# A third place for raw adjacency, tiles laid out anew, turns written out, and the start's low parts moved to VectorE in a two-layer graph network

### Which function is being tuned?

```python
def L0(x, a, kernel):
    out = relu(einsum('bnf,fd->bnd', einsum('bnm,bmf->bnf', a, x), kernel))
    mask = (sum((x != 0), axis=-1, keepdims=True) > 0)
    return out * mask

def L1(x, adj, Wq_w, Wq_b, Wk_w, Wk_b, Wv_w, Wv_b):
    query = x @ Wq_w.T + Wq_b
    keyt = x @ Wk_w.T + Wk_b
    value = x @ Wv_w.T + Wv_b
    weight = adj * exp(einsum('bqd,bkd->bqk', query, keyt))
    weight = weight / sum(weight, axis=2, keepdims=True)
    return einsum('bqk,bkd->bqd', weight, value)

x = layernorm(x + L0(x, adj, L0_kernel))
x = layernorm(x + L1(x, adj, ...))
```

### Which lines change?

Raw adjacency has three places (`RING`) in place of two, and the loads of graph m + 2 wait for the weights of graph m - 1; exp is written into wgt, which takes the room of expo. The tiles are allocated in another order, and wv_h and wv_l get rows of 512 elements, so that the tiles used by large instructions start at multiples of their row lengths. All turns are written out. Graph 0's x is loaded by ScalarE's queue. Graph 1's x_l and four adj_l are made on VectorE; in later turns GpSimd makes three adj_l ahead of the deviations and of x_l. The biases' fold comes behind the transposes of x1 of graph 0, and the wait for it moves from y to v and to ScalarE's y_h. The extra column of the value weights is copied straight into wv_h and wv_l.

```diff
-        adj = sbuf("adj", [P, 2, BLOCKS, NODES])
+        adj = sbuf("adj", [P, RING, BLOCKS, NODES])
@@ sync, turn
-                if exists(i, m) and exists(i, m + 2):
+                if exists(m) and exists(m + 2):
                     for k in range(BLOCKS):
-                        reach(sp, wgt_out, i, m, 4, k + 1)
-                        load_adj(i, m + 2, k)
+                        reach(sp, wgt_out, m - 1, 4, k + 1)
+                        load_adj(m + 2, k)
+                    reach(sp, r_out, m, 2, 2)
+                    load_x(m + 2)
@@ tensor, turn
                     if is_first(m):
                         pe.wait_ge(wqkh_out, 1)
                         pe.wait_ge(wqkl_out, 1)
                         pe.wait_ge(wvc_out, 1)
+                    make_y(m)
+                    if is_first(m):
                         pe.wait_ge(bias_out, 1)
-                    make_y(i, m)
...
-                    if is_first(i, m + 1):
-                        fold_biases()
-                        make_t(i, m + 2, 1, (0, 1))
-                        pe.wait_ge(id_in, 16)
-                    make_x1t(i, m + 1, 0)
...
-                    make_x1t(i, m + 1, 1)
...
-                if is_first(i, m + 1):
-                    make_t(i, m + 2, 1, (2, 3))
+                if is_first(m + 1):
+                    make_t(m + 2, 1)
+                    pe.wait_ge(id_in, 16)
+                    make_x1t(m + 1, 0)
+                    make_x1t(m + 1, 1)
+
+                    fold_biases()
@@ scalar, turn (new order)
+                if is_first(m + 1):
+                    split_x(m + 2)
+                    for k in range(BLOCKS):
+                        split_adj(m + 2, k)
+                    act.wait_ge(fold_mm, 1)
+                    nc.scalar.activation(wqk_h[:, :, :], ...)
+                    sum_x(m + 1, (2, 3))
+                    act.wait_ge(wv_in, 16)
+                    nc.scalar.activation(wv_h[:, :, 0:FEATURES], wv_f[:, :, :], ACT.Copy).then_inc(wvh_out, 1)
                 if now:
+                    if later:
+                        split_adj(m + 2, 0)
+                        split_adj(m + 2, 1)
+                    if is_first(m):
+                        act.wait_ge(bias_out, 1)
                     for fo in range(CHUNKS):
...
+                    if later:
+                        split_adj(m + 2, 2)
+                        split_x(m + 2)
@@ vector, turn
+                if is_first(m + 1):
+                    reach(dve, xh_out, m + 2, 1, 0)
+                    nc.vector.tensor_tensor(x_l[:, :, :], xin[:, 1], as32(x_h[:, :, :]),
+                                            ALU.subtract).then_inc(x1l_out, 1)
+                    for k in range(BLOCKS):
+                        reach(dve, adjh_out, m + 2, 4, k + 1)
                         nc.vector.tensor_tensor(adj_l[:, k, :], adj[:, 1, k, :], as32(adj_h[:, k, :]),
                                                 ALU.subtract).then_inc(adj1l_out, 1)
...
-                if later:
-                    split_t(i, m + 2, 0)
                 if is_first(m + 1):
                     ... wqk_l, then the extra column into wv_h and wv_l (wvc_out) ...
+                elif later:
+                    split_t(m + 2, 0)
                 if after:
                     ... x1t_l ...
+                if is_first(m + 1):
+                    ... bqbk, y_bias (bias_out), wv_l ...
+                    split_t(m + 2, 0)
@@ gpsimd, turn, behind x1b
+                if loads:
+                    split_adj(m + 2, (0, 1, 2))
+                if exists(m - 1):
+                    if not is_last(m - 1):
+                        find_deviation(m - 1, 0)
+                    find_deviation(m - 1, 1)
+                if loads:
+                    split_x(m + 2)
+                    split_adj(m + 2, (3,))
+                if exists(m + 1):
+                    find_first_deviation(m + 1, 0)
+                    find_first_deviation(m + 1, 1)
```

More of the change, by code:

```diff
@@ L58, in build @@
         x_abs = sbuf("x_abs", [P, BLOCKS, FEATURES])
+        wv_h = sbuf("wv_h", [P, CHUNKS, BANK], f32r)
+        wv_l = sbuf("wv_l", [P, CHUNKS, BANK], f32r)
+        w0_h = sbuf("w0_h", [P, CHUNKS, FEATURES], f32r)
+        w0_l = sbuf("w0_l", [P, CHUNKS, FEATURES], f32r)
+        wqk_h = sbuf("wqk_h", [P, CHUNKS, FEATURES], f32r)
+        wqk_l = sbuf("wqk_l", [P, CHUNKS, FEATURES], f32r)
+        w0_f = sbuf("w0_f", [P, CHUNKS, FEATURES])
+        wk_f = sbuf("wk_f", [P, CHUNKS, FEATURES])
+        warm = sbuf("warm", [P, HALF], f32r)
+        ident = sbuf("ident", [P, P])
+        v_h = sbuf("v_h", [P, BLOCKS, VCOLS], f32r)
+        v_l = sbuf("v_l", [P, BLOCKS, VCOLS], f32r)
+        c_key = sbuf("c_key", [P, BLOCKS])
         x_sum = sbuf("x_sum", [P, BLOCKS])
@@ L72, in build @@
         shift2 = sbuf("shift2", [P, BLOCKS])
[L74 to L77, removed]
         wq_f = sbuf("wq_f", [P, CHUNKS, VCOLS])
[L79 to L84, removed]
+        wv_f = sbuf("wv_f", [P, CHUNKS, FEATURES])
         bqr = sbuf("bqr", [P, CHUNKS, P])
@@ L106, in build @@
         x0_in = [sem(f"x0_in{k}") for k in range(BLOCKS)]
-        adj_in = [[sem(f"adj_in{k}_{p}") for p in range(2)] for k in range(BLOCKS)]
+        adj_in = [[sem(f"adj_in{k}_{p}") for p in range(RING)] for k in range(BLOCKS)]
         stored = [sem("stored0"), sem("stored1")]
@@ L136, in build, with reach, reach_dma, exists @@
         norm_out, norm_out_dve = sem("norm_out"), sem("norm_out_dve")
[L138 to L176, removed]
+        def reach(engine, semaphore, m, each, nth):
+            if m * each + nth > 0:
+                engine.wait_ge(semaphore, m * each + nth)
+        def reach_dma(engine, by_turn, m, earlier=0):
+            value = 16 * (m // len(by_turn) + 1 - earlier)
+            if value > 0:
+                engine.wait_ge(by_turn[m % len(by_turn)], value)
+        def exists(m):
+            return 0 <= m < GRAPHS
+        def is_first(m):
+            return m == 0
+        def is_last(m):
+            return m == GRAPHS - 1
+        def each_turn(turn):
+            for m in range(-2, GRAPHS + 1):
+                turn(m)
+        def graph(dram, m):
+            return dram[bass.ds(m, 1), :, :].rearrange("g p n -> (g p) n")
         def passes(high, low, moving_high, moving_low):
@@ L228, in turn @@
                     else:
-                        reach(sp, norm_out, i, m - 1, 2, 2)
-                        sp.dma_start(graph(out, i, m - 1), yout[:, (m - 1) % 2].rearrange("p k f -> p (k f)")
+                        reach(sp, norm_out, m - 1, 2, 2)
+                        sp.dma_start(graph(out, m - 1), yout[:, (m - 1) % 2].rearrange("p k f -> p (k f)")
                                      ).then_inc(stored[(m - 1) % 2], 16)
-                if exists(i, m + 1) and exists(i, m + 3):
-                    reach(sp, r_out, i, m + 1, 2, 2)
-                    if is_first(i, m + 1):
-                        sp.wait_ge(xsum_out, 1)
-                    load_x(i, m + 3)
-                if is_last(i, m):
+                if is_last(m):
                     sp.wait_ge(norm_out, 2 * GRAPHS - 1)
                     store_last(0, (0, 1))
-            each_turn(sp, turn)
+            each_turn(turn)
             sp.wait_ge(stored[0], 16 * GRAPHS // 2)
@@ L300, in make_v @@
                     for n, (st, mv, c) in enumerate(low_last(x1t_h, x1t_l, wv_h, wv_l)):
-                        last = nc.tensor.matmul(psum[:, V_BANK[k], 0:VCOLS], st[:, c, rows], mv[:, c, :],
+                        last = nc.tensor.matmul(psum[:, V_BANK[k], 0:VCOLS], st[:, c, rows], mv[:, c, 0:VCOLS],
                                                 start=(n == 0), stop=(n == 3 * CHUNKS - 1))
@@ L335, in make_first_t, with make_t, make_o @@
                             last.then_inc(t_mm, 1)
-            def make_t(i, m, f, blocks=range(BLOCKS)):
+            def make_t(m, f):
                 if f == 0:
[L339 to L343, removed]
+                    reach(pe, xh_out, m, 1, 0)
+                    if m == 1:
+                        pe.wait_ge(x1l_out, 1)
+                    else:
+                        reach(pe, xl_out, m, 1, -1)
+                    reach(pe, exp_out, m - 2, 4, 4)
+                for k in range(BLOCKS):
                     if f == 0:
-                        reach(pe, adjh_out, i, m, 4, k + 1)
-                        if isinstance(i, int) and i + m == 1 and k < 2:
+                        reach(pe, adjh_out, m, 4, k + 1)
+                        if m == 1:
                             pe.wait_ge(adj1l_out, k + 1)
                         else:
-                            reach(pe, adjl_out, i, m, 4, k + 1 - HEAD_BLOCKS)
+                            reach(pe, adjl_out, m - 2, 4, k + 1)
                     last = add_to_t(f, k)
-                if k == BLOCKS - 1:
-                    last.then_inc(t_mm, 1)
-            def make_o(i, m):
+                last.then_inc(t_mm, 1)
+            def make_o(m):
```

(166 more changed lines are left out.)

287 lines of the change are left out of this document (116 added, 171 removed).

### What did one profiled run look like?

One profiled execution on the slowest core, in us unless ns is written; L12 is line 12 of the kernel. 1 busy time (PEld: TensorE's weight loads), 2 busy tenths in 40 slices (PEclk: granted clock), 3 DMA queues, 4 the chain that ended last, 5 costly groups with the idle time before them and its releaser, 6 DMA issues.

```text
span 444.1 us, 8141 instructions
## 1 busy us (share of the span) xinstructions
PE 431.2 (97%) x2669; PEld 384.4 (87%) x2669; DVE 349.3 (79%) x912; ACT 281.0 (63%) x565; POOL 199.2 (45%) x163
## 2 busy tenths in 40 slices
PE   8989999999999999999999999999999999999893
PEld 7779889898988989899898988989898898989783
DVE  3767688796987969698796978879697896968775
ACT  5576466676665767566676756666676566756363
POOL 3743636353373535537343563635347353541211
PEclk9999999999999999999999999999999999999997
DMA  7412105031230502213050220404123050310102
GB/s 237 176 49 97 48 23 167 1 132 60 72 120 0 189 0 94 94 50 139 0 175 14 94 95 23 166 0 142 47 82 106 4 187 1 102 41 2 47 1 95
DMA packets 15716, 35.26 MB, mean 79 GB/s; under 512 B 1744, under 2 KB 3024, under 8 KB 15696
## 3 DMA queue, kind: packets, MB, share of 16 engines
q1 hardware_dynamic: 15696, 35.01, 23.3%
HBM read 26.61 MB, written 8.39 MB: 79 GB/s over the span
## 4 chain that ended last, share of the span: by engine, by line
PE 86%; DVE 5%; POOL 2%; issue 2%; ACT 1%; DMA 1%; DVEq 1%; POOLq 0%
PE psum L322 19%; PE psum L315 18%; PE psum L380 18%; PE psum L301 10%; PE psum L364 8%; PE psum L273 6%; PE psum L277 3%; PE psum L391 3%; POOL adj_l L770 1%; DMA adj<-in_adj_t 1%; DVE adj_l L653 1%; DVE u L603 1%; DVE r L697 1%; DVE x1t_l L745 1%; POOL x_l L764 1%
## 5 line engine op out<-in xcount | busy, mean ns | idle before, releaser
L770 POOL TENSOR_TENSOR adj_l<-adj,adj_h 128x512 fp32r<-128x512 f32 x58 | 75.3, 1309 | 84.7 <-ACT adj_h L471 84.7
L776 POOL TENSOR_TENSOR rstd<-var,neg_half 128x2 f32<-128x2 f32 x32 | 21.7, 696 | 113.3 <-DVE var L620 113.3
L380 PE MATMUL psum<-v_l,wgt_h 128*128 128x258 f32 x256 | 72.5, 283 | 0.0
L380 PE MATMUL psum<-v_h,wgt_h 128*128 128x258 f32 x256 | 72.5, 283 | 0.0
L380 PE MATMUL psum<-v_h,wgt_l 128*128 128x258 f32 x256 | 72.2, 282 | 0.0
L537 ACT ACTIVATE expo<-psum,c_key 128x512 f32<-128x512 f32 x64 | 43.8, 684 | 24.2 <-PE psum L315 23.4
L590 DVE TENSOR_TENSOR t_l<-psum,t_h 128x512 fp32r<-128x512 f32 x32 | 22.1, 691 | 45.6 <-ACT t_h L475 45.6
L322 PE MATMUL psum<-adj_h,x_h 128*128 128x512 f32 x128 | 52.8, 412 | 1.3 <-DVE adj_l L653 1.0
L322 PE MATMUL psum<-adj_h,x_l 128*128 128x512 f32 x128 | 50.4, 394 | 0.0
L322 PE MATMUL psum<-adj_l,x_h 128*128 128x512 f32 x128 | 50.1, 392 | 0.0
L315 PE MATMUL psum<-x1t_h,y_h 128*128 128x512 f32 x128 | 49.9, 390 | 0.0
(11 more groups left out here) (85 smaller groups left out, 1142.1 us busy)
## 6 DMA issues: line engine op xcount, KB each, us to landing
adj<-in_adj_t SPq DMA_DIRECT2D x64, 256.0 KB, 3.4
xin<-in_x SPq DMA_DIRECT2D x15, 512.0 KB, 3.8
out<-yout SPq DMA_DIRECT2D x15, 512.0 KB, 2.9
xin<-in_x SPq DMA_DIRECT2D x4, 128.0 KB, 4.4
wq_f<-in_wq_bq SPq DMA_DIRECT2D x1, 258.0 KB, 5.8
wv_f<-in_wv_t SPq DMA_DIRECT2D x1, 258.0 KB, 6.3
w_f<-in_w SPq DMA_DIRECT2D x1, 256.0 KB, 5.3
wk_f<-in_wk SPq DMA_DIRECT2D x1, 256.0 KB, 5.6
```

Of the source, the lines that this page charges most:

```text
L380: last = nc.tensor.matmul(psum[:, Q_BANK[q], 0:VCOLS], st[:, k, q * P:(q + 1) * P], mv[:, k, :], start=(k == 0 and n == 0), stop=(k == BLO ...
L770: nc.gpsimd.tensor_tensor(adj_l[:, k, :], adj[:, m % 2, k, :], as32(adj_h[:, k, :]), ALU.subtract).then_inc(adjl_out, 1)
```

### How fast was the old version?

| what | before |
|---|---|
| median of three runs | 446.61 us |
| the profiled execution, its time | 445.88 us |
| the profiled execution, its span | 444.1 us |
| TensorE busy | 431.2 us (97%) |
| VectorE busy | 349.3 us (79%) |
| ScalarE busy | 281.0 us (63%) |
| GpSimd busy | 199.2 us (45%) |
| TensorE's share of the chain that ended last | 86% |
| TensorE busy in 0 to 10, 10 to 20, 20 to 30 us | 8.19, 8.98, 8.57 us |

### What was predicted before the run?

TensorE was taken to bound the kernel, with only the start open: 2.4 us gained there, some 0.6 us given back in turn 0, stated net 1.9 us; likeliest 444.7 us, range 443.2 to 447.4.

### Faster or slower?

Change in run time: -1.5%.

The kernel takes 439.88 us (median of four runs, 439.44 to 441.08), against 446.84 us before on the same chip: a ratio of 0.9848, with a 95% interval of 0.9831 to 0.9865. It is 7 us faster; the forecast was 2 us.

What follows compares the result with a forecast made beforehand.

Steps and rivals of the forecast that it cites:

- The step that failed: Turns 1 and later: TensorE busy for all 26.3 us, so loop removal, third adjacency place or shorter VectorE work gain nothing.
- The start, put at 2.4 us: Before turn 0: moving graph 1's low parts to VectorE and reordering behind x1 start turn 0 near 25.9, 2.4 us earlier.
- Both terms: Start: graph 1's low parts all on VectorE, r 0.9 us earlier; new order behind x1, together 2.4 us.
- The start's transfers: Start: the DMA queues were priced at nothing.
- The 0.6 us to be given back in turn 0: Turn 0: ScalarE's x_sum, t_h and two adj_h ahead of y_h may make the scores wait some 0.6 us.
- The way to a slower kernel: GpSimd's x_l ends later, delaying attention's last wgt_l 0.25 us in each of 14 turns: about 448.3 us; slower 0.12.
- The tail, said to be unchanged: End of the kernel: no change in time was claimed.

### Why was the prediction wrong?

The direction was right and the size was not: the kernel became 7 us faster (0.9848) where 2 us were forecast. The main cause of the measured outcome is the order in which ScalarE and GpSimd make the adjacency's high and low parts for graph m + 2. With that order alone put back, the kernel took 442.85 us in place of 439.88, and its turns 1 to 13 gave back 3.06 us of the 3.80 they had gained. The second is the start, which became 2.85 us shorter counted from the first product of the real work.

**The step that failed: that TensorE is busy in all of a turn, so that nothing in the change can shorten one.** A turn shrank from 26.34 to 26.04 us, 3.80 us over thirteen turns. The window's busy time was read as work. A 512-wide product is recorded with 0.39 us and starts 0.23 us after the one before, so a late product can hide in the overlap, and the held one is itself drawn longer (0.50 us). In the kernel before, the twelve products of t's first half (adjacency by x) took 2.86 to 2.92 us in turns 1 to 13, once 3.18, but 2.75 us in turn 0; and in each of those thirteen turns the tenth product started 0.05 to 0.15 us after GpSimd's fourth adj_l ended. All of this stood in the trace of before. The new order has that adj_l ready 3.9 us ahead of t. It needs the raw adjacency earlier: with two places the load for graph m + 2 waits for the weights of graph m, which are made late in the same turn, and the third place lifts that. But with the third place, the written-out turns and the layout kept and only the old order put back, t's first half was at 2.91 to 2.95 us again, twice near 3.17, and a turn at 26.28 us. So it holds that neither the loop's removal nor the third place shortens a turn by itself.

**The layout, which was not in the sum.** It acts on TensorE. With the new layout alone on the old kernel y went from 2.79 to 2.72 us, v from 2.90 to 2.87, t's second half from 2.86 to 2.83 and o from 2.85 to 2.87: 1.5 us over thirteen turns. But TensorE then came sooner to the wait for adj_l, and t's first half gave 1.0 us back, so the turns gained 0.46 us (0.8 us by the times, 445.56 against 446.32). Thirty-two unused bytes ahead of wgt in the changed kernel cost 0.8 us over the same turns. So two gains that look separate are not: the layout pays in full only where the wait is gone. The new order without the new layout was not run.

**The start, put at 2.4 us with turn 0 near 25.9.** Turn 0 started at 25.89 in place of 28.32, and that close a hit is partly luck: the first product came 0.42 us later in this execution than before (7.62 against 7.20). Counted from it the start shrank by 2.85 us, and a second profiled execution of the changed kernel had turn 0 at 25.48. Both terms were there. With graph 1's x_l and two adj_l back on GpSimd the start was 1.25 us longer (the prediction gave 0.9 us to moving them): a VectorE operation on two tiles that begins while GpSimd works on such tiles ends only after it. The Trainium skill states this in "SBUF — State Buffer", section "SBUF: two separate sides": the port pair shared by the two engines is an exclusive lock; of a VectorE operation with two SBUF inputs and a GpSimd operation that reads SBUF, whichever starts first has it for the whole instruction, and the other blocks. The trace agrees: two adj_l took 4.25 us beside GpSimd, four took 2.49 us without. With the old order around the transposes put back the start was 1.90 us longer (the prediction left 1.5 us for it). The two together exceed the 2.85 us that separate the starts (21.12 us from first product to turn 0 before, 18.27 after), so they overlap. After the change turn 0 waits for no copy or low part of VectorE: from the first product on, the chain that ended last is TensorE's own work.

**The start's transfers, priced at nothing.** No gain from them shows: the first product came at 7.20 us before, and at 7.12 to 7.92 us in the six profiled executions with the new queue for graph 0's x.

**The 0.6 us to be given back in turn 0: not there.** Turn 0 took 26.15 us against 26.21 before. ScalarE's two adj_h did delay y_h, which ran from 28.70 to 29.96, but the scores start only behind v, at 31.61, with the low part in time. The forecast's net of 1.9 us should also have been 1.8, 2.4 less 0.6. Of the 4.8 us between the forecast (444.7) and the result, 3.8 are the turns and 0.6 this term; the last 0.4 are within the spread of the executions.

**The way to a slower kernel, that GpSimd's x_l would end later and hold up the attention.** It didn't happen. (Its price, 0.25 us in each of 14 turns on top of 444.7, gives 448.2 and not 448.3.) VectorE's product of exp and adjacency does begin when x_l ends, at 116.35 in the trace of before. But GpSimd makes its early adj_l where it had been idle, so x_l ends 9.3 us into a turn (87.44, in a turn that starts at 78.10) in place of 9.2, and attention took 5.76 us in every turn 1 to 13. The late piece that cost time was the adj_l at the end of the turn.

**The tail, said to be unchanged,** lost 0.27 us in turn 14, most of it a gap of 0.28 us on VectorE between the last reciprocal of the sums and the scaling behind it, which before followed without a gap. It was absent with two adj_l of graph 1 moved back to GpSimd, whose turn 14 took 22.42 us; its cause is open.

### What carries over to other kernels?

Busy time of an engine whose instructions overlap in the trace is an upper bound of its work, not the work: compare the start-to-start time of equal instructions in different phases, and look at the end of the producer beside the start of each first consumer. When one phase is slower per product than another of the same shape, look for something late there, even with no idle time shown; but it need not be. Here t's first half was late, while y, at 2.79 us for twelve products against the 2.73 of the scores, was slow by the place of its tiles. The producer's end tells the two apart: in the late phase the held product starts within 0.15 us of it, turn after turn. And before adding up two gains, ask whether the first only brings the engine sooner to a wait that the second would remove.

### What did the runs show of the hardware?

- The place of tiles in SBUF changes TensorE's rate by up to 3%, both ways. With 32 unused bytes ahead of wgt, which move wgt, wv, w0, wqk and all behind them, y takes 2.80 us for 12 products in place of 2.72 and o 2.80 us for 24 in place of 2.87; t's first half takes 2.77 us in place of 2.73 and the scores 5.49 in place of 5.47, though their own tiles did not move. The runs don't show the rule behind it.
- The other engines gained nothing from the layout that the profile shows. With the layout alone on the old kernel VectorE's wgt took 684 ns in place of 683, GpSimd's adj_l 1310 in place of 1309, and ScalarE's copy into wgt_h 628 in both.
- The first 256 KB of adjacency landed 4.24 to 4.82 us after its issue in the six profiled executions with the same first loads, which moves the whole execution by as much; differences below about 0.6 us in the start need the trace, counted from the first product.
- The higher of TensorE's two clock levels was granted from 10.7 us in one profiled execution and from 4.3 to 6.8 us in the seven others. In that one, the kernel with 32 unused bytes, the first seven products started 0.43 us apart in place of 0.23, and the first t took 6.8 us in place of 5.7.
- A loop of two turns cost TensorE nothing: before the change, turns in the loop (2 to 11) and written-out ones (1, 12, 13) have the same phases.
